# A layer of causal attention and feed-forward on one core: diagonal tiles first, values' bank in rotation, transfers in pieces

## The chip, the core and the metric

One Trainium2 chip; the program runs on one of its cores. The metric is the device time of one execution in microseconds, the median of the runs on one chip; lower is better.

## What is computed

A sequence of 2048 positions, 128 wide, goes through latent attention with 16 heads (8 wide each, latent width 64), a residual and layer norm, a linear layer with weights and inputs rounded to fp8, and a second residual and layer norm. Cut to what matters:

```python
Q = (x @ Wq.T).reshape(b, t, 16, 8)
latent_k, latent_v = x @ Wk_down.T, x @ Wv_down.T
q_lat = einsum('bthd,hdl->bthl', Q, q_to_latent)
logits = einsum('bthl,bsl->bhts', q_lat, latent_k) / sqrt(64)      # causal
attn = softmax(where(causal, logits, -1e30))
heads = einsum('bhtl,hld->bthd', einsum('bhts,bsl->bhtl', attn, latent_v), v_up)
x = layernorm(x + heads.reshape(b, t, 128) @ Wout.T)
x = layernorm(x + fp8(x) @ fp8(ffn_weight).T + ffn_bias)
```

## The kernel before

The queries are cut into 4 chunks of 512. A unit is one chunk and one head, 64 in all; chunk c needs 4(c + 1) key tiles of 128, so units have 4, 8, 12 and 16 tiles and there are 640 tiles. F[u] is the number of unit u's first tile. The last four tiles of a unit are its diagonal ones, where only part of the queries sees the keys.

Float32 is kept by splitting queries and keys into three bf16 parts, 8 rows each, laid out as 72 rows (nine products); three more rows hold the negated maximum, also in three parts, against rows of ones. So a unit's exponents come straight out of the matmul.

Each tile passes TensorE three times. In the **maximum pass** (`max_tile`, L802; matmul L821) scores go to `s_bank`, a ring of four PSUM banks, and VectorE takes their maxima: two full tiles at a time (`reduce_pair`, L1099), diagonal ones singly (L1108 in chunk 0, L1112 elsewhere, with the mask added). When a unit's tiles are done VectorE negates the maximum (L1118), GpSimd splits it (`split_max`, L497), TensorE turns it (`turn_max`, L891, matmul L895) and ScalarE copies it into three rows of `q_aug` (`copy_max`, L700). In the **exponential pass** (`score_tile`, L829; matmul L840) the scores go to one of three banks `t_bank`, and ScalarE writes the exponential to `probs`, a ring of 16 tiles (`exp_tile`, L683). In the **value pass** (`value_tile`, `value_diagonal`; matmul L847) the probabilities meet the values in `o_bank`. The diagonal blocks are masked on GpSimd first (`mask_unit`, L515).

Three heads (a triplet; the last head of a chunk is alone) add up in one `o_bank`. After a triplet ScalarE copies the bank out (`copy_sums`, L689 and L690), TensorE turns it (`turn_sums`, L903 and L905, in float32), ScalarE copies it again (`take_sums`, L696), VectorE inverts the sums (L1138) and GpSimd scales the heads. After a chunk its output projection, norms and linear layer follow in pieces between the tiles of the next chunk (`AFTER` and the tables by it).

Every engine has one queue in order, written out by hand over slots: slot g holds the score tile g, the maximum tiles up to `S_UP_TO[g]`, and the value tile of slot g - 6 (`LAG`). `LEAD`, by chunk, says how many tiles the maxima are ahead; where it rises, odd slots take two maximum tiles. For the first unit of a triplet the value tiles begin three slots late and then come two to a slot (`VALUE_SLOT`, L98), since the one `o_bank` must have been copied. Turns of maxima that find a unit's last value step between 8 slots after their last maximum tile and 3 slots before their use are put there (`HOST`), the others in a slot of their own (`TURN_AT`). The banks `t_bank` go round in the order of claims: score tiles, turned maxima, turned sums and the chunk's later steps all take the next one, and TensorE waits there until the use three claims ago has been read (`claim`, L773).

Queries' and keys' parts of each chunk are stored to DRAM and come back as the 72 rows, for four units at a time (`load_rows`, on the sync queue; 576 KB). Unit 0's rows are copied inside SBUF (`direct_q_rows`, `direct_k_rows`); units 1 to 3 form the first load. The rows of ones of chunks 1 to 3 are copied from chunk 0's, 432 KB each (L427); x is loaded whole, 1 MB (L431).

## Time and profile before

| | us |
|---|---|
| median of 3 runs | 475.17 (474.82 to 476.86) |
| the profiled execution | 476.1 |
| its span, first to last instruction | 474.3 |
| TensorE busy | 435.3 (92%) |
| VectorE busy | 380.7 (80%) |
| ScalarE busy | 384.1 (81%) |
| GpSimd busy | 174.9 (37%) |

PE is TensorE's matmuls, PEld its weight loads, DVE VectorE, ACT ScalarE, POOL GpSimd, SP the sync engine; a q behind the name is the engine's instruction queue. An instruction's time includes its way through the engine, so back to back instructions overlap and a step's cost is the distance to the next one's start. Float32 matmuls run in two passes, so a value tile's four matmuls stand as x8. A bracket at the end of a row says how long the engine had been idle before it and what released it. The granted clock (PEclk) is a share of 2.4 GHz.

### The profile page before, as it was taken

Reading aid. Unit: us, or ns where it says so; the run is one execution under the profiler, and the core shown is the slowest. Engines: PE = TensorE matmul, PEld = TensorE weight load, DVE = VectorE, ACT = ScalarE, POOL = GpSimd, SP = SyncE. Lnnn points to the kernel's source line nnn. Section 1 sums busy time; section 2 is a strip of 40 time slices with the busy share of each in tenths; the row PEclk is TensorE's granted clock in tenths of the full one; section 3 lists DMA queues with packets and bytes.
Section 4 is the critical chain, followed back from the end, with each engine's and each line's share of the span. In section 5 each row is a group of like instructions: output and inputs, shape, how many; then the busy total and the mean of one; then the engine's idle time right before and its main releaser. Section 6 shows DMA issues by size and latency. Waiting matters only on the chain.

```text
span 474.3 us, 25575 instructions
## 1 busy us (share of the span) xinstructions
PE 435.3 (92%) x10948; PEld 289.1 (61%) x10948; DVE 380.7 (80%) x840; ACT 384.1 (81%) x818; POOL 174.9 (37%) x502
## 2 busy tenths in 40 slices
PE   5599898999999999999999999999999999999971
PEld 1366664766676566665666675765665766757550
DVE  4577689799898988888989898889798998988007
ACT  3368787899998868898888887789898898988962
POOL 6245444657856213461612121125325211111101
PEclk9999899999999999999999999999999999999996
DMA  4546223130323200200100101000100000000000
GB/s 136 144 118 169 76 53 102 27 86 5 86 67 83 54 3 4 53 4 3 54 25 24 34 3 53 5 3 3 54 4 3 27 3 3 3 5 3 3 3 22
DMA packets 10684, 19.08 MB, mean 40 GB/s; under 512 B 1531, under 2 KB 7027, under 8 KB 10491
## 3 DMA queue, kind: packets, MB, share of 16 engines
q1 hardware_dynamic: 9988, 16.43, 12.8%
q8 instruction: 86, 1.41, 1.3%
q0 software_dynamic: 224, 0.55, 0.4%
q10 hardware_dynamic: 360, 0.48, 0.4%
q14 instruction: 26, 0.21, 0.1%
HBM read 11.78 MB, written 4.19 MB: 34 GB/s over the span
## 4 chain that ended last, share of the span: by engine, by line
PE 72%; ACT 11%; DVE 7%; issue 4%; DMA 2%; POOL 2%; SPq 1%; ACTq 0%; DVEq 0%; POOLq 0%
PE o_bank L847 22%; PE t_bank L840 22%; PE s_all L821 21%; ACT probs L683 6%; DVE tile_max L1099 4%; ACT q_aug L700 3%; PE t_bank L903 2%; PE t_bank L895 1%; DMA k_aug<-k_parts_dram 1%; PE t_bank L905 1%; ACT more_sums L689 1%; PE t_bank L789 1%; PE t_bank L798 1%; PE t_bank L925 1%; DMA q2l_sb<-in_q2lT 1%
## 5 line engine op out<-in xcount | busy, mean ns | idle before, releaser
L683 ACT ACTIVATE probs<-t_bank 128x512 f32<-128x512 f32 (+3 forms) x640 | 314.1, 534 | 55.5 <-PE t_bank L840 42.8
L840 PE MATMUL t_bank<-q_aug,k_aug 99*32 99x512 bf16 (+3 forms) x2560 | 245.7, 351 | 10.0 <-ACT q_aug L700 5.4
L1099 DVE TENSOR_REDUCE tile_max<-s_all 128x2 f32<-128x1024 f32 x192 | 228.8, 1220 | 27.0 <-PE s_all L821 24.2
L821 PE MATMUL s_all<-k_aug,q_aug 72*32 72x512 bf16 (+3 forms) x2560 | 240.5, 351 | 7.8 <-DMA k_aug<-k_parts_dram 2.5
L847 PE MATMUL o_bank<-probs,v_head 128*32 128x128 f32 x4352 | 224.2, 272 | 1.1 <-POOL probs L515 1.1
L847 PEld LDWEIGHTS o_bank<-probs,v_head 128*32 128x32 f32 x4352 | 143.6, 110 | 52.8 <-POOL probs L515 1.8
L821 PEld LDWEIGHTS s_all<-k_aug,q_aug 72*32 72x32 bf16 x2560 | 76.0, 96 | 41.8 <-DVE tile_max L1099 24.9
L840 PEld LDWEIGHTS t_bank<-q_aug,k_aug 99*32 99x32 bf16 x2560 | 76.5, 95 | 40.3 <-ACT q_aug L700 16.0
L1112 DVE CUSTOM_DVE_ANT_0 masked_scores<-s_all,mask 128x128 bf16<-128x128 f32 x192 | 86.3, 488 | 15.1 <-PE s_all L821 8.4
L515 POOL TENSOR_SCALAR_AFFINE_SELECT probs<-probs 128x512 f32<-128x512 f32 x64 | 40.8, 637 | 53.9 <-ACT probs L683 35.5
L503 POOL CAST max_parts<-neg_max 128x4 bf16<-128x4 f32 x63 | 12.2, 193 | 124.1 <-DVE neg_max L1118 123.5
L1108 DVE TENSOR_REDUCE tile_max<-s_all 128x1 f32<-128x128 f32 (+1 forms) x64 | 29.2, 484 | 16.3 <-PE s_all L825 15.9
L700 ACT ACTIVATE q_aug<-t_bank 3x512 bf16<-3x512 f32 x64 | 37.6, 587 | 5.7 <-PE t_bank L895 4.1
L549 POOL TENSOR_TENSOR heads_q<-turned,inverse 128x96 f32<-128x96 f32 (+1 forms) x23 | 7.8, 338 | 67.4 <-DVE inverse L1138 67.4
L895 PE MATMUL t_bank<-ident_b,max_parts 128*3 128x128 bf16 x256 | 24.9, 219 | 1.9 <-DVE max_parts L1130 1.4
L895 PEld LDWEIGHTS t_bank<-ident_b,max_parts 128*3 128x3 bf16 x256 | 16.9, 84 | 10.9 <-ACT probs L683 2.2
L1138 DVE RECIPROCAL inverse<-turned 128x12 f32<-128x12 f32 (+1 forms) x24 | 5.1, 212 | 21.1 <-ACT turned L696 21.1
L825 PE MATMUL s_all<-mask,ident_b 128*32 128x128 bf16 x256 | 18.4, 229 | 0.0
L495 POOL COPY v_head<-v_all 128x32 f32<-128x32 f32 (+3 forms) x64 | 16.2, 253 | 0.0
L1112 DVE DVE_READ_ACCUMULATOR2_ANT tile_max<- 128x1 f32 x192 | 16.1, 84 | 0.0
L509 POOL TENSOR_TENSOR max_parts<-max_rest,max_parts 128x4 bf16<-128x4 f32 x63 | 13.1, 207 | 5.1
L505 POOL TENSOR_TENSOR max_rest<-neg_max,max_parts 128x4 f32<-128x4 f32 x63 | 12.6, 201 | 5.3
(129 smaller groups left out, 244.9 us busy)
## 6 DMA issues: line engine op xcount, KB each, us to landing
q_aug<-q_parts_dram SPq DMA_DIRECT2D x15, 288.0 KB
k_aug<-k_parts_dram SPq DMA_DIRECT2D x45, 96.0 KB
k_aug<-k_aug SPq DMA_DIRECT2D x3, 432.0 KB
q_parts_dram<-q_parts SPq DMA_DIRECT2D x10, 128.0 KB, 2.6
k_parts_dram<-k_parts SPq DMA_DIRECT2D x10, 128.0 KB, 3.4
xT_sb<-in_xT SPq DMA_DIRECT2D x3, 256.0 KB, 3.6
out<-z SPq DMA_DIRECT2D x3, 256.0 KB, 2.3
xT_sb<-in_xT ACTq DMA_DIRECT2D x1, 256.0 KB, 3.4
```

What stands on the lines that cost most here:

```text
L495: pool.tensor_copy(v_head[:, s, 0:n, b * D:(b + 1) * D], v_all[:, 0:n, h * D:(h + 1) * D]).then_inc(v_ready, 1)
L515: pool.affine_select(out=d, in_=d, compare_op=ALU.is_ge, fill=0.0, base=0, pattern=[[0, BC], [1, BT]], channel_multiplier=-1).then_inc(mas ...
L683: act.activation(probs[:, p + o:p + CW], t_bank[BANK_T[g] % T_RING][:, o:CW], ACT.Exp).then_inc(t_exped, 1)
L700: act.activation(q_aug[MAX_ROW:MAXED, u % Q_RING, :], t_bank[BANK_M[u] % T_RING][TURN_ROW:TURN_ROW + PARTS, :], ACT.Copy).then_inc(max_cop ...
L821: mm = pe.matmul(s_bank[i % S_RING][m:m + COL, 0:w], q_aug[0:ROWS, u % Q_RING, r * BT + m:r * BT + m + COL], keys, start=True, stop=c > 0)
L825: mm = pe.matmul(s_bank[i % S_RING][m:m + COL, w - BT:w], ident_b[:, m:m + COL], mask[:, CW - BT:], start=False, stop=True)
L840: mm = pe.matmul(bank[m:m + COL, o:CW], k_aug[0:MAXED, j // BC, h, j % BC * BT + m:j % BC * BT + m + COL], q_aug[0:MAXED, u % Q_RING, o:CW ...
L847: return pe.matmul(to, v_head[:, v_slot(UNITS[u][1]), g - F[u], :], probs[:, p:p + BT], start=start, stop=stop)
L895: mm = pe.matmul(bank[TURN_ROW:TURN_ROW + PARTS, r * BT:(r + 1) * BT], max_parts[:, u % M_RING, r, 0:PARTS], ident_b[:], start=True, stop= ...
L1099: dve.tensor_reduce(tile_max[:, u % M_RING, r:r + 2, cc], scores, AX.X, ALU.max).then_inc(s_reduced, 1)
L1108: dve.tensor_reduce(tile_max[:, u % M_RING, r, c:c + 1], s_bank[i % S_RING][:, 0:w], AX.X, ALU.max).then_inc(s_reduced, 1)
L1112: dve.tensor_tensor_reduce(masked_scores[:, r % 2, 0:w], s_bank[i % S_RING][:, 0:w], mask[:, CW - w:], 1.0, -3.0e38, ALU.add, ALU.max, til ...
```

## The change

1. A unit's diagonal tiles come first in the exponential and value passes, its full tiles behind them (`key_tile`). The maximum pass keeps its order. The mask runs in slot F+5, the three diagonal value steps in slots F+7 to F+9, the full tiles six slots after their score, one to a slot. Turns of maxima are hosted by the last diagonal step.
2. `LEAD` is 16, 22, 22, 30.
3. `o_bank` joins the score banks: four banks are handed out first come, first served, each with the use that must be read before (`BANK_USES`, `borrow`). Each triplet's sums take one in its first diagonal step and give it back when the next triplet takes its own. ScalarE copies sums behind the exponential and the maximum of the slot, not ahead of them.
4. Unit 1's rows are also copied inside SBUF, by six transfers on GpSimd's queue; the first load has units 2 and 3.
5. The ones are copied in pieces of four heads (108 KB), x is loaded in 16 pieces of 64 KB near their use, with semaphores of their own; the two weights of the end are loaded at slot 42 and not 20, the weights' rounding begins in slot 52 and not 40.

```diff
-    VALUES_END = [F[u + 1] - 1 + LAG + (c == 0 and h % 3 == 0) for u, (c, h) in enumerate(UNITS)]
-    S_RING, T_RING, Q_RING, P_RING, M_RING = 4, 3, 12, 16, 8
-    LEAD = (16, 20, 28, 36)
+    VALUES_END = [F[u + 1] - 1 + LAG for u in range(NU)]
+    DIAGONAL_END = [F[u] + BC - 1 + LAG for u in range(NU)]
+    S_RING, T_BANKS, Q_RING, P_RING, M_RING = 4, 4, 12, 16, 8
+    LEAD = (16, 22, 22, 30)
...
-        hosts = [w for w in range(NU) if w not in HOST and S_LAST_AT[u] + 8 <= VALUES_END[w] <= F[u] - 3]
+        hosts = [w for w in range(NU) if w not in HOST and S_LAST_AT[u] + 8 <= DIAGONAL_END[w] <= F[u] - 3]
...
-    VALUE_SLOT = [F[u] + LAG + (max(j, 3 + j // 2) if h % 3 == 0 else j) for u, (c, h) in enumerate(UNITS) for j in range(SIZE[u])]
-    DIAGONAL_SLOT = [[VALUES_END[u] - 1 + n // 2 if c == 0 and h % 3 == 0
-                      else VALUES_END[u] - DIAGONAL + 1 + n for n in range(DIAGONAL)] for u, (c, h) in enumerate(UNITS)]
+    PV_AT = {g + LAG: g for g in range(NT) if g - F[UNIT_OF[g]] >= BC}
+    DIAGONAL_AT = {DIAGONAL_END[u] - DIAGONAL + 1 + n: (u, n) for u in range(NU) for n in range(DIAGONAL)}
...
-    ONES_AT = {22: 1, 80: 2, 180: 3}
-    TAIL_AT = 20
+    ONES_AT = {first + 4 * n: (c, 4 * n) for c, first in ((1, 24), (2, 84), (3, 184)) for n in range(4)}
+    TAIL_AT = 42
+    X_AT = {first + 4 * b: c * BC + b for c, first in enumerate((46, 150, 330, 500)) for b in range(BC)}
-    WEIGHTS_AT = {40 + 4 * n: n for n in range(9)}
-    LOADS = [(0, 1), (1, 3)] + [(u, 4) for u in range(4, NU, 4)]
+    WEIGHTS_AT = {52 + 4 * n: n for n in range(9)}
+    LOADS = [(0, 1), (1, 1), (2, 2)] + [(u, 4) for u in range(4, NU, 4)]
...
+    def borrow(table, kind, i):
+        bank, before = free.pop(0)
+        table[i] = len(BANK_USES)
+        BANK_USES.append((bank, before))
+        if kind == "o" and i:
+            free.append((BANK_USES[BANK_O[i - 1]][0], ("o", i - 1)))
+        elif kind != "o":
+            free.append((bank, (kind, i)))
...
+        if g in FIRST_VALUES_AT:
+            borrow(BANK_O, "o", FIRST_VALUES_AT[g])
+        if g in COPY_MAX_AT and g not in TURN_AT:
+            borrow(BANK_M, "m", COPY_MAX_AT[g])
+
+    def key_tile(u, j):
+        return BC * UNITS[u][0] + j if j < BC else j - BC
...
-            pool.dma_start(*direct_k_rows(1)).then_inc(rows_direct_pool, 16)
+            pool.dma_start(*direct_k_rows(0, 1)).then_inc(rows_direct_pool[0], 16)
+            for i in range(PARTS):
+                pool.dma_start(*direct_q_rows(1, i)).then_inc(rows_direct_pool[1], 16)
+            for i in range(PARTS):
+                pool.dma_start(*direct_k_rows(1, i)).then_inc(rows_direct_pool[1], 16)
...
-                if F[u + 1] + 1 == g:
+                if F[u] + BC + 1 == g:
                     mask_unit(u)
...
-                if g in COPY_SUMS_AT:
-                    copy_sums(COPY_SUMS_AT[g])
                 if 0 <= g < NT:
                     exp_tile(g)
                 if g in COPY_MAX_AT:
                     copy_max(COPY_MAX_AT[g])
                 if g in VALUES_AT:
                     copy_values(VALUES_AT[g])
+                if g in COPY_SUMS_AT:
+                    copy_sums(COPY_SUMS_AT[g])
...
                 if h % 3 == 0:
-                    pe.wait_ge(sums_copied, 2 * n)
-                if u == 0:
-                    pe.wait_ge(rest_ready, EARLY)
+                    claim(BANK_O[n])
```

## Rows read from the trace of the kernel before

**Rows 1.** Stage table: stretch, length, busy PE PEld DVE ACT POOL (instructions), PEclk, DMA share, GB/s.

```profile
372.80:382.50 9.70, 9.70 (x256) 6.95 (x251) 9.06 (x16) 8.85 (x18) 1.67 (x6) 1.00 0.01 3
```

**Rows 2.** ScalarE in order of time: start, us, line, operation; a triplet changes at 361.

```profile
361.39 0.59 ACT L700 ACTIVATE q_aug<-t_bank 3x512 bf16<-3x512 f32 x1
362.00 0.27 ACT L689 ACTIVATE more_sums<-o_bank 32x128 f32<-32x128 f32 x1
...
372.77 0.59 ACT L700 ACTIVATE q_aug<-t_bank 3x512 bf16<-3x512 f32 x1
```

**Rows 3.** VectorE in order of time, the same stretch.

```profile
377.22 7.34 DVE L1099 TENSOR_REDUCE tile_max<-s_all 128x2 f32<-128x1024 f32 x6 [0.29 <-PE s_all L821]
```

**Rows 4.** TensorE in order of time, at that change of triplet.

```profile
362.03 0.40 PE L840 MATMUL t_bank<-q_aug,k_aug 99*32 99x512 bf16 x4
362.26 0.23 PE L821 MATMUL s_all<-k_aug,q_aug 72*32 72x128 bf16 x4
362.96 0.40 PE L840 MATMUL t_bank<-q_aug,k_aug 99*32 99x512 bf16 x4 [0.47 <-ACT probs L683]
363.44 0.43 PE L903 MATMUL t_bank<-ident_f,sums 128*32 128x128 f32 x8
363.80 0.26 PE L905 MATMUL t_bank<-ident_f,more_sums 32*32 32x32 f32 x8
```

**Rows 5.** Copies of maxima on ScalarE, chunks 1 and 2.

```profile
138.06 0.59 ACT L700 ACTIVATE q_aug<-t_bank 3x512 bf16<-3x512 f32 x1
...
142.72 0.59 ACT L700 ACTIVATE q_aug<-t_bank 3x512 bf16<-3x512 f32 x1
...
148.48 0.59 ACT L700 ACTIVATE q_aug<-t_bank 3x512 bf16<-3x512 f32 x1
...
255.07 0.59 ACT L700 ACTIVATE q_aug<-t_bank 3x512 bf16<-3x512 f32 x1
...
262.24 0.59 ACT L700 ACTIVATE q_aug<-t_bank 3x512 bf16<-3x512 f32 x1
...
271.02 0.59 ACT L700 ACTIVATE q_aug<-t_bank 3x512 bf16<-3x512 f32 x1
```

**Rows 6.** The same copies, entering chunk 2.

```profile
158.64 0.59 ACT L700 ACTIVATE q_aug<-t_bank 3x512 bf16<-3x512 f32 x1
...
177.51 0.59 ACT L700 ACTIVATE q_aug<-t_bank 3x512 bf16<-3x512 f32 x1
```

**Rows 7.** The start in order of time, and the landing of one transfer.

```profile
11.14 0.69 DVE L1055 TENSOR_TENSOR k_parts<-rest,k_parts 128x512 bf16<-128x512 f32 x1
...
11.40 0.53 POOL L466 DMA_DIRECT2D k_parts_dram<-k_parts  x1
...
12.13 0.59 POOL L479 DMA_DIRECT2D k_aug<-k_parts  x1 [0.19 <-issue]
...
18.91 0.38 PE L895 MATMUL t_bank<-ident_b,max_parts 128*3 128x128 bf16 x4 [1.41 <-DVE max_parts L1130]
...
21.75 0.24 PE L821 MATMUL s_all<-k_aug,q_aug 72*32 72x128 bf16 x4 [2.46 <-DMA k_aug<-k_parts_dram]
...
k_aug<-k_parts POOLq DMA_DIRECT2D x1, 24.0 KB, 2.6
```

**Rows 8.** Stage table, four short stretches of the first 80 us.

```profile
22.30:26.00 3.70, 3.70 (x84) 2.68 (x80) 2.09 (x7) 1.41 (x3) 0.94 (x5) 0.54 0.83 172
47.30:49.10 1.80, 0.02 (x3) 0.00 (x0) 0.04 (x1) 0.51 (x2) 1.05 (x6) 1.00 0.50 155
50.00:53.20 3.20, 3.20 (x60) 1.72 (x55) 1.70 (x4) 3.09 (x9) 1.52 (x6) 0.50 0.30 84
72.00:80.00 8.00, 6.81 (x160) 3.91 (x156) 7.14 (x25) 5.86 (x15) 2.31 (x8) 1.00 0.52 137
```

**Rows 9.** The end in order of time, two operations.

```profile
456.70 0.64 POOL L515 TENSOR_SCALAR_AFFINE_SELECT probs<-probs 128x512 f32<-128x512 f32 x1 [2.67 <-ACT probs L683]
...
457.39 0.86 PE L847 MATMUL o_bank<-probs,v_head 128*32 128x128 f32 x20 [0.65 <-POOL probs L515]
```

More of the change, by code:

```diff
@@ L142, in postln_block_kernel @@
+    FIRST_VALUES_AT = {}
+    for n, (c, t) in enumerate(TRIPLETS):
+        u = c * H + 3 * t
+        FIRST_VALUES_AT[DIAGONAL_END[u] - DIAGONAL + 1] = n
     for g in SLOTS:
         if 0 <= g < NT:
-            BANK_T[g] = len(BANKS)
-            BANKS.append(("t", g))
-        if g in COPY_MAX_AT:
-            BANK_M[COPY_MAX_AT[g]] = len(BANKS)
-            BANKS.append(("m", COPY_MAX_AT[g]))
+            borrow(BANK_T, "t", g)
+        if g in TURN_AT:
+            borrow(BANK_M, "m", TURN_AT[g])
@@ L312, in postln_block_kernel @@
         out_ready = sem("out_ready")
+        x_loaded = [sem(f"x_loaded{c}") for c in range(NC)]
         rows_direct = sem("rows_direct")
-        rows_direct_pool = sem("rows_direct_pool")
+        rows_direct_pool = [sem(f"rows_direct_pool{u}") for u in range(2)]
         ones_copied = [sem(f"ones_copied{c}") for c in range(NC)]
@@ L399, in load_rows @@
                 sp.dma_start(q_aug[0:ROWS, s:s + k, :],
-                             q_rows.broadcast_to([PARTS * D, PARTS, k * CW])).then_inc(rows_loaded[(n - 1) % 4], 16)
-                for i in range(1 if n == 1 else PARTS):
-                    sp.dma_start(*k_rows(n, i)).then_inc(rows_loaded[(n - 1) % 4], 16)
+                             q_rows.broadcast_to([PARTS * D, PARTS, k * CW])).then_inc(rows_loaded[(n - 2) % 4], 16)
+                for i in range(1 if n == 2 else PARTS):
+                    sp.dma_start(*k_rows(n, i)).then_inc(rows_loaded[(n - 2) % 4], 16)
             def store_out(c):
@@ L417, in _ @@
             sp.dma_start(k_dram[0, :, 2, :, :].rearrange("d h t -> h d t"), k_parts[:, 0, 2, :]).then_inc(last_parts_stored, 16)
-            for n in range(1, 4):
+            for n in range(2, 5):
                 load_rows(n)
@@ L434, in _ @@
                         store_part(PARTS_AT[g - 14], i)
-                for n in range(4, len(LOADS)):
+                for n in range(5, len(LOADS)):
                     if F[LOADS[n][0] + 4 - Q_RING] + 1 == g:
@@ L835, in score_tile @@
                     if h == 0 and c > 0:
[L836 to L837 removed]
+                        pe.wait_ge(ones_copied[c], 64)
+                o = j * BT if j < BC else 0
+                t = key_tile(u, j)
                 bank = claim(BANK_T[g])
                 for m in range(0, BT, COL):
[L840 removed]
+                    mm = pe.matmul(bank[m:m + COL, o:CW], k_aug[0:MAXED, t // BC, h, t % BC * BT + m:t % BC * BT + m + COL],
                                    q_aug[0:MAXED, u % Q_RING, o:CW], start=True, stop=True)
@@ L846, in value_piece, with sums_bank @@
                 p = g % P_RING * CW + q * BT
-                return pe.matmul(to, v_head[:, v_slot(UNITS[u][1]), g - F[u], :], probs[:, p:p + BT], start=start, stop=stop)
+                return pe.matmul(to, v_head[:, v_slot(UNITS[u][1]), key_tile(u, g - F[u]), :], probs[:, p:p + BT], start=start, stop=stop)
+            def sums_bank(u):
+                c, h = UNITS[u]
+                return used_bank(BANK_O[c * 6 + h // 3])
             def own_piece(g, q):
@@ L1018, in _ @@
                         max_tile(i)
-                for i in range(max(g - LAG - BC, 0), min(g + 1, NT)):
-                    u = UNIT_OF[i]
-                    if VALUE_SLOT[i] == g and i - F[u] < BC * UNITS[u][0]:
-                        value_tile(i)
-                for u in range(NU):
-                    for step in range(DIAGONAL):
-                        if DIAGONAL_SLOT[u][step] == g:
-                            value_diagonal(u, step)
+                if g in PV_AT:
+                    value_tile(PV_AT[g])
+                if g in DIAGONAL_AT:
+                    value_diagonal(*DIAGONAL_AT[g])
             pe.wait_ge(heads_scaled, len(TRIPLETS))
```

127 lines of the change are left out of this document (59 added, 68 removed).

## The prediction, made before the changed kernel ran

> **What bounds the kernel now.** I read the table of stages first, then one unit of the last chunk on each engine, then the places where the unit's rhythm breaks. A unit is one head of one chunk; in the last chunk it has 16 tiles. In the plain stretch between two copies of maxima TensorE is busy for all 9.70 us, while VectorE has 9.06 and ScalarE 8.85 [rows 1]. So an undisturbed unit costs TensorE's own work, 9.70 us, and VectorE stands close behind: six double reductions take 7.34 us, 0.61 us a tile, with 0.29 us idle ahead of them [rows 3]. No edit takes a matmul away, so nothing of these 9.70 us can go. What can go lies where the rhythm breaks, in five places, priced in turn.
>
> **1. The change of triplet.** Every third head the sums leave PSUM. The unit with that change takes 11.38 us (372.77 - 361.39) [rows 2], 1.68 more than the plain one; in chunk 2 it is 8.78 against 7.17, 1.61 more, in chunk 1 5.76 against 4.66, 1.10 more [rows 5]. The turning of the sums itself is TensorE work, 363.44 to 364.06, 0.62 us [rows 4], and it stays. The rest, 1.06, 0.99 and 0.48 us, is waiting. Its cause stands in ScalarE's order: the copy of a maximum (at 361.39, 0.59) and the copies of the sums (the first at 362.00, 0.27) follow one another directly [rows 2], so the exponentials behind them come late and the next score tile waits 0.47 us for one [rows 4]. Two more things crowd there: the first value tiles of a triplet are held back three slots and then issued two to a slot, since the only values' bank has to be copied first.
>
> After the change the copies of the sums stand in slot F+6 (F is the unit's first slot), the copy of a maximum in slot F+9, and the values are one tile a slot, as a new bank is claimed in slot F+7. That removes the pile of 0.59 and two copies and the held-back tiles. It adds two things. The claim in slot F+7 takes a score bank, so the score tiles behind it wait for exponentials one tile nearer: a score tile moves TensorE on by some 0.22 us (362.03 to 362.26) [rows 4], a maximum tile and a value tile by as much, so a slot is 0.66 and two are 1.32; against that stand 0.22 for the score, 0.18 by which its matmuls' 0.40 outlast that [rows 4], and some 0.6 for the exponential, as for the other copies of 512 columns: 1.0. That fits. And in slot F+9 the turn of the sums and the turn of a maximum now meet. From the start of score F+9 TensorE needs 0.22 + 0.62 + 0.22 + 0.22 + 0.2 = 1.48 us; ScalarE can then copy the maximum (0.59) and behind it the turned sums (of the size of the other copies, 0.27), with 0.18 until the last matmul is through: 2.5 us; TensorE wants that bank for score F+11 at 1.48 + 0.66 = 2.14. So I keep a wait of **0.35 us**. Its bounds: 0, if the banks give enough slack, and 1.65, the old wait of 1.06 and one exponential (some 0.6) on top, if the shorter ring makes TensorE wait a tile more. I take 0.35 since the plain unit, which has the same turn and copy of a maximum, shows no wait [rows 1]. Saved at each change: 0.71 in chunk 3, 0.64 in chunk 2, 0.13 in chunk 1; for chunk 0 the mean of the last two, 0.4. Four in each chunk lie clear of other breaks: 2.8 + 2.6 + 0.5 + 1.6 = **7.5 us**.
>
> **2. How far the maxima run ahead.** LEAD goes from 16, 20, 28, 36 tiles to 16, 22, 22, 30. Where it rises, every second slot takes two maximum tiles, and VectorE at 0.61 a tile needs 0.92 a slot. Entering chunk 2 it rises by 8 before, which is 16 slots at 0.92 against 7.17 / 12 = 0.60 [rows 3, 5], 5.1 us; the 20 slots there take 18.87 us (177.51 - 158.64) [rows 6] where 20 plain ones and a change of triplet take 11.95 + 1.61, which agrees (5.3). That rise is gone. Entering chunk 1 it is 6 tiles and not 4: 4 slots more at 0.92 against 4.66 / 8 = 0.58: 1.35 back. At the end six more slots carry a maximum tile of 0.22 on TensorE, 1.3 in all; ScalarE's exponentials run beside it and hide part, I take half: 0.6 back. The maxima of chunk 2 are then turned 3 slots ahead of their use and not 7, those of chunk 3 7 and not 11; three slots are what chunk 1 has before, whose plain unit is even [rows 5]. Sum **3.1 us**. Its ends: 1 (the maxima of the first two units of chunk 3 are now ready only one slot ahead, where chunk 2's were, and TensorE waits up to 1 us for each) and 4.
>
> **3. The start.** Unit 1's rows go through DRAM now, and TensorE stands 2.46 us for them, to 21.75 [rows 7]. After the change GpSimd copies them straight from SBUF: six transfers behind the one that is issued at 12.13 for 0.59 us; at 0.6 each the last goes out at 15.7 and, at 2.6 to land, is there at 18.3 [rows 7]. Ahead of it TensorE has the turn of unit 0's maxima, 18.91 to 19.29 [rows 7]. So unit 1 starts at 19.3 and not 21.75: **2.5 us**. GpSimd's clearing of the value tiles moves by six issues, 3.5 us; the first user comes behind unit 1's score tiles, later still, and hides it. The next load carries two units and not three, so unit 2's rows come no later. After the gap TensorE's clock fell to the lower of its two levels, 1.2 GHz, for nearly all of 22.3 to 26.0 (0.54 granted, TensorE busy throughout) [rows 8]; at 2.4 GHz that stretch would be 1.8 us shorter. I count none of it, since a gap of 1.4 us ahead of 18.91 remains [rows 7]; it widens the range.
>
> **4. The stop at 47 us.** From 47.3 to 49.1 TensorE does 0.02 us of work in the middle of a score tile, and the DMA engines are busy for half of it; then TensorE runs 3.2 us at the lower level of its clock, 1.2 GHz (0.50 granted) [rows 8]. Ahead of it the queue put out, back to back, the rows of four units (576 KB), x whole (1 MB), two weights and a 432 KB copy of the ones: 2.2 MB. My reading, not shown by any row: the engine's own instructions come late behind these. A burst of a load and ones together, 1.0 MB, stands at 72 to 80 us, and there TensorE is busy 6.81 of 8 us at 2.4 GHz throughout [rows 8]. After the change the largest burst is the load with three quarters of the ones, 0.9 MB. So I take the 1.8 us as gone, and of the 1.6 us that the lower level costs (half of 3.2) half, 0.8, as VectorE follows close: **2.6 us**, between 0 and 3.4.
>
> The pieces themselves (12 copies of ones for 3, 16 of x for 1) go out on the sync queue, which stands idle between loads; the last piece for chunk 1 goes out in slot 36 and is used in slot 64, x of chunk 0 by slot 58 and 89, and the weights that VectorE waits for in slot 52 follow the load of slot 33. I cost them at nothing; were the weights late, VectorE and all maxima behind it would stand.
>
> **5. The end.** The last four tiles are diagonal ones now, so the mask (0.64) and the 20 matmul passes behind it (0.86) stand on the chain [rows 9]. With full tiles last, one value tile is left, 8 of 20 passes, 0.34. The same tiles run on ScalarE in another order, which costs nothing but some 0.1 for a longer last exponential: 0.64 + 0.52 - 0.1 = 1.1, and the change of triplet just ahead of it saves its 0.7: **1.8 us**. The mask that moves to the head of each unit keeps its distance of two slots to its first user.
>
> **Sum.** 7.5 + 3.1 + 2.5 + 2.6 + 1.8 = 17.5 us. The profiled execution took 476.1 us with a span of 474.3; so 456.8 for the span, 458.6 for that run. The median of the three runs is 475.17, 0.9 below the profiled one: 457.7, which I give.
>
> **The rivals.**
> (a) The shared ring makes new waits: **slower**. Place: slots F+7 to F+11 of each first unit of a triplet. Price: at the bound of 1.65 a change, against 0.82 on average before (1.06, 0.99, 0.48 and, for chunk 0, the mean of the last two, 0.74), 24 times 0.83 = 19.9 us, which outweighs the other terms' 10.0: 485. It decides from a wait of about 1.25 us a change on. For it: the copy of the turned sums stands behind a copy of a maximum. Against: TensorE's own additional work there (0.62 + 0.2) nearly covers ScalarE's (0.59 + 0.27).
> (b) The maxima come late: chunks 2 and 3 leave 8 slots between the last maximum tile and its turn, before 10. At 0.3 us for each of 32 units 9.6 us are lost: 467. Against: chunk 1 has 8 slots before, and its plain unit takes 4.66 [rows 5], close to its matmuls.
> (c) The transfers bring nothing: unit 1's rows are late on GpSimd, or the stop at 47 us comes back elsewhere. Terms 3 and 4 fall away: 462.8. For the first half: GpSimd shares VectorE's hours. At 11.40 it issued a transfer in 0.53 us beside a VectorE subtraction of two SBUF operands at 11.14 [rows 7], no longer than the others. The Trainium skill's page SBUF - State Buffer, in "Who interferes with whom", says that a GpSimd-issued transfer can stand still while VectorE holds the port they share, and that only some VectorE forms take it wholly; by it each of the six issues could wait out one such operation, 6 times 0.69 = 4.1 us by that subtraction's length, and the rows would come at 22.4, no sooner than now: 460.2. The row shows no such wait, so this half gets 0.04, the other 0.11.
> (d) The changes of triplet cost nothing beyond the 0.62, and the start keeps the upper clock: 24 times 0.35 and 1.8, 10.2 less: 447.5.
> (e) The change does not do what it says: VectorE, with 0.6 us less than TensorE in a unit [rows 1], takes over as the bound in each chunk, and most of the waits come back under its name: about 474.
>
> **How the numbers follow.** Forecast 0.45, (a) 0.08, (b) 0.12, (c) 0.15, (d) 0.16, (e) 0.04. A measurement of this kernel can tell about 0.5%, 2.4 us, from no change. Faster: forecast, (b), (c), (d), 0.88; same: (e), 0.04; slower: (a), 0.08. The range goes from (d) to a little over (b), 447 to 469; it leaves out (a), (e) and the tails.
>
> **What would show it.** Unit times of 9.7 and, with a change of triplet, 10.7 in chunk 3 (7.2 and 8.1 in chunk 2); no two-a-slot stretch in the first 16 slots of chunk 2; unit 1's maxima from 19.3; no empty stretch of TensorE near 47; no mask between the last exponential and the last values. It is wrong if TensorE's waits for exponentials or copies grow where a triplet begins, if TensorE waits for split maxima, or if a plain unit takes longer than now.

## The result and the profile after

The changed kernel takes 473.5 us (median of 16 runs, 471.3 to 475.3) against 475.3 for the kernel before in the same sessions: a ratio of 0.995, 95% interval 0.993 to 0.997. That is faster by half a per cent where 457.7 was forecast, with a range of 447 to 469. The prediction was wrong: of 17.5 us some 2 came.

The page of the changed kernel, its span, TensorE's busy time, the queue that brings instructions, and the costliest line of TensorE (busy time, mean ns of one, idle time ahead of it and what ended most of that):

```profile
span 472.1 us, 25603 instructions
PE 428.7 (91%) x10948; PEld 297.1 (63%) x10948; DVE 385.1 (82%) x840; ACT 388.5 (82%) x818; POOL 177.2 (38%) x508
q8 instruction: 86, 1.41, 1.3%
L865 PE MATMUL t_bank<-q_aug,k_aug 99*32 99x512 bf16 (+3 forms) x2560 | 250.3, 350 | 17.5 <-ACT turned L718 9.2
```

Lines have moved with the change: in the changed kernel L865 is a score tile, L872 a value tile, L920 the turn of a maximum, L928 and L930 that of the sums, and on ScalarE L705 is the exponential, L722 the copy of a maximum and L718 the copy of the turned sums. The last row has the main cause already: score tiles stand 17.5 us, 9.2 of it for the copy of the turned sums (L718), a wait that TensorE's list of before does not have.

To see where time goes, take the start of the exponential of the same tile in each profile, counted off in ScalarE's order of time (tile 0, 64 and 384 are shown), and subtract. Rows of the kernel before, and then of the changed one:

```profile
25.09 0.59 ACT L683 ACTIVATE probs<-t_bank 128x512 f32<-128x512 f32 x1
...
74.12 0.60 ACT L683 ACTIVATE probs<-t_bank 128x512 f32<-128x512 f32 x1 [0.56 <-PE t_bank L840]
...
290.54 0.60 ACT L683 ACTIVATE probs<-t_bank 128x512 f32<-128x512 f32 x1 [0.57 <-PE t_bank L840]
```

```profile
21.55 0.59 ACT L705 ACTIVATE probs<-t_bank 128x512 f32<-128x512 f32 x1
...
72.32 0.60 ACT L705 ACTIVATE probs<-t_bank 128x512 f32<-128x512 f32 x1 [0.56 <-PE t_bank L865]
...
289.75 0.60 ACT L705 ACTIVATE probs<-t_bank 128x512 f32<-128x512 f32 x1 [0.56 <-PE t_bank L865]
```

The changed kernel is 3.54 us ahead at tile 0, 1.80 at tile 64, 0.79 at tile 384. All stretches (minus is faster; the last column is experiment 1, below):

| slots | what lies there | forecast | after - before | experiment 1 - before |
|---|---|---|---|---|
| start to 32 | start, stop at 47 us | -5.1 | -2.6 | -3.7 |
| 32 to 64 | changes of triplet, chunk 0 | -1.6 | +0.8 | -1.3 |
| 64 to 80 | maxima further ahead, chunk 1 | +1.35 | +1.1 | +1.1 |
| 80 to 192 | changes, chunk 1 | -0.5 | +3.1 | +0.6 |
| 192 to 216 | entry of chunk 2 | -5.1 | -2.4 | -2.7 |
| 216 to 384 | changes, chunk 2 | -2.6 | -0.8 | -3.1 |
| 384 to 416 | entry of chunk 3 | 0 | +0.7 | +0.7 |
| 416 to 592 | changes, chunk 3 | -2.8 | -2.0 | -3.6 |
| 592 to last tile | maxima at the end | +0.6 | +0.5 | +0.5 |
| behind the last tile | end | -1.8 | -0.7 | -0.7 |
| sum | | -17.5 | -2.25 | -12.2 |

Four places hold nearly all of the miss: the changes of triplet (7.5 forecast to come off, 1.1 added: 0.8 + 3.1 - 0.8 - 2.0), the entry of chunk 2, the start with the stop, and the end.

**The change of triplet.** ScalarE in the changed kernel: three units of chunk 0 with a change between the first two rows, then a change in chunk 1, then in chunk 3.

```profile
50.06 0.59 ACT L722 ACTIVATE q_aug<-t_bank 3x512 bf16<-3x512 f32 x1 [0.42 <-PE t_bank L920]
...
58.65 0.59 ACT L722 ACTIVATE q_aug<-t_bank 3x512 bf16<-3x512 f32 x1 [0.42 <-PE t_bank L920]
...
147.20 0.59 ACT L722 ACTIVATE q_aug<-t_bank 3x512 bf16<-3x512 f32 x1 [0.83 <-PE t_bank L920]
147.81 0.28 ACT L718 ACTIVATE turned<-t_bank 128x128 f32<-128x128 f32 x1
...
353.15 0.59 ACT L722 ACTIVATE q_aug<-t_bank 3x512 bf16<-3x512 f32 x1
...
363.38 0.59 ACT L722 ACTIVATE q_aug<-t_bank 3x512 bf16<-3x512 f32 x1 [0.36 <-PE t_bank L920]
363.99 0.28 ACT L718 ACTIVATE turned<-t_bank 128x128 f32<-128x128 f32 x1
...
373.82 0.59 ACT L722 ACTIVATE q_aug<-t_bank 3x512 bf16<-3x512 f32 x1
...
383.51 0.59 ACT L722 ACTIVATE q_aug<-t_bank 3x512 bf16<-3x512 f32 x1
```

TensorE at those two changes:

```profile
148.14 0.24 PE L865 MATMUL t_bank<-q_aug,k_aug 99*32 99x128 bf16 x4 [0.49 <-ACT turned L718]
...
362.13 0.40 PE L928 MATMUL t_bank<-ident_f,sums 128*32 128x128 f32 x8
...
362.88 0.22 PE L920 MATMUL t_bank<-ident_b,max_parts 128*3 128x128 bf16 x1
...
364.32 0.40 PE L865 MATMUL t_bank<-q_aug,k_aug 99*32 99x512 bf16 x4 [0.39 <-ACT turned L718]
```

TensorE turns the sums at 362.13 and the maximum at 362.88. ScalarE copies in the other order: it stands 0.36 us idle for the turn of the maximum, copies that, and only then the sums, which have long been ready. TensorE wants the sums' bank first. So the pair holds up score tile F+11 by 0.39 us in chunk 3 and 0.49 in chunk 1, where ScalarE stood 0.83. Three units of chunk 3 take 30.36 us (383.51 - 353.15); before they took 30.78 (11.38 + 2 times 9.70) [rows 1, 2].

### The profile page after: what moved, and what is told of

The parts are those of the page before. It is cut to its first block, busy times and chain, and to the rows that moved or that the text cites. A ratio compares the mean times of both kernels' runs of the same rounds, so it can differ in the third digit from the quotient of the medians.

```text
span 472.1 us, 25603 instructions
## 1 busy us (share of the span) xinstructions
PE 428.7 (91%) x10948; PEld 297.1 (63%) x10948; DVE 385.1 (82%) x840; ACT 388.5 (82%) x818; POOL 177.2 (38%) x508
## 3 DMA queue, kind: packets, MB, share of 16 engines
q8 instruction: 86, 1.41, 1.3%
## 4 chain that ended last, share of the span: by engine, by line
PE 68%; ACT 11%; DVE 10%; issue 6%; DMA 2%; POOL 1%; SPq 1%; ACTq 0%; DVEq 0%; POOLq 0%
PE t_bank L865 23%; PE s_all L845 20%; PE t_bank L872 19%; ACT probs L705 7%; DVE tile_max L1120 6%; ACT q_aug L722 2%; PE t_bank L928 1%; ACT turned L718 1%; PE t_bank L930 1%; PE t_bank L920 1%; DVE masked_scores L1133 1%; DMA k_parts_dram<-k_parts 1%; PE t_bank L811 1%; DMA q2l_sb<-in_q2lT 1%; DMA k_aug<-k_parts_dram 1%
## 5 line engine op out<-in xcount | busy, mean ns | idle before, releaser
L705 ACT ACTIVATE probs<-t_bank 128x512 f32<-128x512 f32 (+3 forms) x640 | 320.3, 534 | 47.4 <-PE t_bank L865 29.9
L865 PE MATMUL t_bank<-q_aug,k_aug 99*32 99x512 bf16 (+3 forms) x2560 | 250.3, 350 | 17.5 <-ACT turned L718 9.2
L1120 DVE TENSOR_REDUCE tile_max<-s_all 128x2 f32<-128x1024 f32 x192 | 231.7, 1222 | 26.9 <-PE s_all L845 19.7
L845 PE MATMUL s_all<-k_aug,q_aug 72*32 72x512 bf16 (+3 forms) x2560 | 245.1, 349 | 4.5 <-DVE tile_max L1120 1.7
L872 PE MATMUL t_bank<-probs,v_head 128*32 128x128 f32 x4352 | 240.2, 272 | 1.3 <-POOL probs L537 0.7
L872 PEld LDWEIGHTS t_bank<-probs,v_head 128*32 128x32 f32 x4352 | 151.3, 110 | 59.0 <-issue 4.1
L865 PEld LDWEIGHTS t_bank<-q_aug,k_aug 99*32 99x32 bf16 x2560 | 81.2, 94 | 44.9 <-ACT turned L718 13.9
L845 PEld LDWEIGHTS s_all<-k_aug,q_aug 72*32 72x32 bf16 x2560 | 78.8, 96 | 26.9 <-DVE tile_max L1120 15.3
L722 ACT ACTIVATE q_aug<-t_bank 3x512 bf16<-3x512 f32 x64 | 37.6, 587 | 10.7 <-PE t_bank L920 9.6
L920 PE MATMUL t_bank<-ident_b,max_parts 128*3 128x128 bf16 x256 | 24.9, 218 | 2.7 <-DVE max_parts L1151 1.4
L920 PEld LDWEIGHTS t_bank<-ident_b,max_parts 128*3 128x3 bf16 x256 | 17.1, 84 | 10.5 <-issue 3.1
L1159 DVE RECIPROCAL inverse<-turned 128x12 f32<-128x12 f32 (+1 forms) x24 | 5.2, 217 | 18.5 <-ACT turned L718 18.1
L849 PE MATMUL s_all<-mask,ident_b 128*32 128x128 bf16 x256 | 16.2, 220 | 0.0
```

Source lines behind the costliest of these rows:

```text
L705: act.activation(probs[:, p + o:p + CW], used_bank(BANK_T[g])[:, o:CW], ACT.Exp).then_inc(t_exped, 1)
L722: act.activation(q_aug[MAX_ROW:MAXED, u % Q_RING, :], used_bank(BANK_M[u])[TURN_ROW:TURN_ROW + PARTS, :], ACT.Copy).then_inc(max_copied, 1)
L845: mm = pe.matmul(s_bank[i % S_RING][m:m + COL, 0:w], q_aug[0:ROWS, u % Q_RING, r * BT + m:r * BT + m + COL], keys, start=True, stop=c > 0)
L849: mm = pe.matmul(s_bank[i % S_RING][m:m + COL, w - BT:w], ident_b[:, m:m + COL], mask[:, CW - BT:], start=False, stop=True)
L865: mm = pe.matmul(bank[m:m + COL, o:CW], k_aug[0:MAXED, t // BC, h, t % BC * BT + m:t % BC * BT + m + COL], q_aug[0:MAXED, u % Q_RING, o:CW ...
L872: return pe.matmul(to, v_head[:, v_slot(UNITS[u][1]), key_tile(u, g - F[u]), :], probs[:, p:p + BT], start=start, stop=stop)
```

## The experiments

Each is one edit, run beside the kernel before on the same chip; ratios are to that kernel, with a 95% interval.

**1. The copies in the other order.**

```diff
+                if g in TURN_SUMS_AT:
+                    take_sums(TURN_SUMS_AT[g])
                 if g in COPY_MAX_AT:
                     copy_max(COPY_MAX_AT[g])
...
-                if g in TURN_SUMS_AT:
-                    take_sums(TURN_SUMS_AT[g])
```

> The changed kernel with one thing moved: ScalarE copies the turned sums ahead of the copy of a maximum in the slot where both stand, no longer behind it. Theory S (the miss lies in the order on ScalarE: the turned sums sit in a bank that TensorE wants back first, and their copy waits for the turn of a maximum that TensorE issues later): the three-unit stretch with a change of triplet falls from 30.4 us to about 30.0 in chunk 3, and from 16.3 to about 15.1 in chunk 1; over 24 changes 8 to 12 us go, so 462 to 466 us. Rival R (the ring is a bank short once the values' bank is taken out of it, whatever the order of the copies): the waits move from the turned sums to the exponentials, and the time stays within 2.5 us of the changed kernel's 473.5.

463.9 us, ratio 0.973 (0.970 to 0.976), 9.6 us less than the changed kernel by the medians. The page's row of the score tiles; then ScalarE's copies: two with three units of chunk 0 between them, and the change in chunk 3 from the first to the last of three units:

```profile
L865 PE MATMUL t_bank<-q_aug,k_aug 99*32 99x512 bf16 (+3 forms) x2560 | 257.0, 349 | 7.3 <-ACT q_aug L722 5.0
```

```profile
48.97 0.59 ACT L722 ACTIVATE q_aug<-t_bank 3x512 bf16<-3x512 f32 x1 [0.26 <-PE t_bank L920]
...
56.53 0.59 ACT L722 ACTIVATE q_aug<-t_bank 3x512 bf16<-3x512 f32 x1 [0.26 <-PE t_bank L920]
...
344.92 0.59 ACT L722 ACTIVATE q_aug<-t_bank 3x512 bf16<-3x512 f32 x1
...
354.69 0.27 ACT L718 ACTIVATE turned<-t_bank 128x128 f32<-128x128 f32 x1
355.15 0.59 ACT L722 ACTIVATE q_aug<-t_bank 3x512 bf16<-3x512 f32 x1 [0.19 <-PE t_bank L920]
...
374.71 0.59 ACT L722 ACTIVATE q_aug<-t_bank 3x512 bf16<-3x512 f32 x1
```

Idle time ahead of score tiles falls from 17.5 to 7.3 us, and the copy of the sums is no longer what ends it. Three units of chunk 3 take 29.79 us (374.71 - 344.92) after 30.36; three of chunk 0 take 7.56 (56.53 - 48.97) after 8.59 (58.65 - 50.06). Theory S is shown: the wait came from the order of two copies on ScalarE. What the ring itself is worth, experiment 8 tells.

**2. The sums turned two slots later,** so that the two don't meet.

```diff
-    TURN_SUMS_AT = {g + 4: n for n, g in enumerate(SUMS_AT)}
-    INVERT_AT = {g + 6: n for n, g in enumerate(SUMS_AT)}
-    SCALE_AT = {g + 7: n for n, g in enumerate(SUMS_AT)}
+    TURN_SUMS_AT = {g + 6: n for n, g in enumerate(SUMS_AT)}
+    INVERT_AT = {g + 8: n for n, g in enumerate(SUMS_AT)}
+    SCALE_AT = {g + 9: n for n, g in enumerate(SUMS_AT)}
```

> The changed kernel with the turning of the sums two slots later (F+11 in place of F+9 of the next unit; its inversion and scaling two slots later too), so that it no longer falls in the slot of a maximum's turn and copy. Theory S (the meeting of the two in one slot makes the wait): 8 to 12 us go as with the other order of the copies, 462 to 466 us. Rival R (the shared ring is a bank short around the change, wherever the turn stands): within 2.5 us of 473.5.

467.6 us, ratio 0.980 (0.978 to 0.983): 6.0 less than the changed kernel, not 8 to 12. The list of TensorE's waits has a new line (total us, times, longest):

```profile
PE t_bank L928 <- ACT q_aug L722: 3.2, 12, 0.4
```

Two slots on, the turn of the sums itself claims a bank of the ring that the copy of the maximum has only just left. The meeting is gone, but the distance in the ring counts as well as the slot.

**3. LEAD as before.**

```diff
-    LEAD = (16, 22, 22, 30)
+    LEAD = (16, 20, 28, 36)
```

> The changed kernel with the maxima 16, 20, 28 and 36 tiles ahead, as before the change. My prediction's step 2 says that the change of LEAD is worth 3.1 us, so 476.6 without it. The theory from the changed kernel's trace says that it is worth about nothing (-0.5 to +1 us: the first 24 slots of chunk 2 gained 2.4 and not 5.1, and the entry of chunk 1, that of chunk 3 and the end gave back 1.1, 1.0 and 0.8): 472.5 to 474.5, with the first 24 slots of chunk 2 longer by 2 to 5 us, and those three places shorter.

474.3 us, ratio 0.996 (0.994 to 0.999), 0.8 more than the changed kernel by the medians, which such a measurement can't tell from nothing. The first 24 slots of chunk 2 take 21.7 us (159.20 to 180.88 in its profile) against 18.9 (162.18 to 181.07): 2.8, not 5.1. The two programs differ in nothing before slot 64, and yet this profile is 2.1 us ahead there, by the stops of the start (experiment 11); from slot 64 on it is 3.5 us slower, 1.7 of it one such stop at 341 us. So LEAD was worth about 1 by the medians and 1.9 by the profiles with that stop left out, not 3.1.

**4. Transfers whole,** on the changed kernel.

```diff
-    ONES_AT = {first + 4 * n: (c, 4 * n) for c, first in ((1, 24), (2, 84), (3, 184)) for n in range(4)}
-    TAIL_AT = 42
-    X_AT = {first + 4 * b: c * BC + b for c, first in enumerate((46, 150, 330, 500)) for b in range(BC)}
+    ONES_AT = {22: 1, 80: 2, 180: 3}
+    TAIL_AT = 20
...
-                    sp.dma_start(x_sb[:, b, :], x[b * BT:(b + 1) * BT, :]).then_inc(x_loaded[b // BC], 16)
+                    sp.dma_start(x_sb[:], x.rearrange("(b p) e -> p b e", p=BT)).then_inc(x_loaded[0], 16)
```

> The changed kernel with the transfers of before: the ones of a chunk in one piece, x whole, and output weights and x at slot 20, the weights' conversion at slot 40. My prediction's step 4 says 2.6 us more, 476.1. Theory I (TensorE stops where its own instructions come late behind a burst of transfers): a stop of 1 us or more near 45 us of the span, and slots 28 to 40 lose 2 to 3 us; the later slots keep that loss. Rival: the stops at 26.5 and 31.5 us of the changed kernel come from something else than transfers, are the same here, and the time stays at 473.5 with no stop near 45 us.

474.4 us, ratio 0.996 (0.994 to 0.999), 0.9 more, within what can be told. The stop is back, in the middle of a tile (three of its four matmuls ahead of it, one behind):

```profile
45.71 0.29 PE L842 MATMUL s_all<-k_aug,q_aug 72*32 72x256 bf16 x3
47.56 0.27 PE L842 MATMUL s_all<-k_aug,q_aug 72*32 72x256 bf16 x1 [1.56 <-issue]
```

Slots 28 to 32 lose 1.7 us by it, and later slots give 1.0 back. So the pieces do what step 4 said, and are worth about 1 by the medians, not 2.6.

**5. The start as before,** on experiment 1 (GpSimd's six transfers and the splitting of the first load taken back).

```diff
-    LOADS = [(0, 1), (1, 1), (2, 2)] + [(u, 4) for u in range(4, NU, 4)]
+    LOADS = [(0, 1), (1, 3)] + [(u, 4) for u in range(4, NU, 4)]
...
-            for i in range(PARTS):
-                pool.dma_start(*direct_q_rows(1, i)).then_inc(rows_direct_pool[1], 16)
-            for i in range(PARTS):
-                pool.dma_start(*direct_k_rows(1, i)).then_inc(rows_direct_pool[1], 16)
```

> Experiment 1's kernel (463.9 us) with the start of before: unit 1's rows come through DRAM with those of units 2 and 3, in one load of three units, and GpSimd issues none of them. My prediction's step 3 says 2.5 us more, 466.4. Theory I (TensorE starts 3.2 us sooner, but its own instructions do not come sooner, so that stops in slots 4 to 12 give most of it back): the first score tile 3.2 us later, the lead down to about 2 us by slot 12, and 0.5 to 2 us more at the end, 464.4 to 465.9.

465.9 us, ratio 0.979 (0.976 to 0.982): 2.0 more by the medians, 3.0 by the ratios (0.979 - 0.973, of 476). The first exponential comes 2.8 us later, that of slot 12 2.3, of slot 32 1.65, and the last one 1.7. My 2.5 lies within; the two expectations lie too close to be told apart.

**6. A burst that nobody reads,** on experiment 1.

```diff
+                if g == 250:
+                    sp.wait_ge(t_ready, 250)
+                    for i in range(3):
+                        sp.dma_start(dump[i], x).then_inc(dumped, 16)
```

> Experiment 1's kernel (463.9 us) with three transfers of 1 MB more, x from DRAM to a scratch array in DRAM, issued by the sync queue at slot 250 in the middle of chunk 2; nothing reads the copy. Theory I (TensorE's instructions come by the same DMA engines and are late behind a burst): TensorE stops in the middle of chunk 2, near 195 to 215 us, for 1 us or more at a time, with no wait for a tile at its side, 2 to 6 us in all: 466 to 470. Rival: the stops near 27, 33 and 47 us come from data that TensorE waits for; nothing waits for this copy, so chunk 2 takes what it took and the time stays within 1 us of 463.9.

468.1 us, ratio 0.982 (0.980 to 0.985), 4.2 more by the medians. TensorE in order of time, and the table of stages (columns as in [rows 1]):

```profile
200.78 0.40 PE L852 MATMUL s_all<-k_aug,q_aug 72*32 72x512 bf16 x2
204.15 0.39 PE L852 MATMUL s_all<-k_aug,q_aug 72*32 72x512 bf16 x2 [2.97 <-issue]
```

```profile
194.00:202.00 8.00, 7.17 (x191) 5.01 (x182) 6.81 (x13) 7.22 (x15) 6.10 (x15) 1.00 1.00 346
202.00:210.00 8.00, 5.86 (x131) 5.38 (x135) 3.17 (x9) 4.16 (x8) 1.17 (x1) 0.79 0.15 53
```

The same stretches of experiment 1:

```profile
194.00:202.00 8.00, 7.73 (x212) 5.80 (x212) 7.05 (x14) 6.92 (x15) 7.31 (x20) 1.00 0.04 9
202.00:210.00 8.00, 7.79 (x213) 5.45 (x204) 7.08 (x14) 7.33 (x17) 2.53 (x6) 1.00 0.02 4
```

For these 8 us the DMA engines are busy throughout, and TensorE stops 2.97 us between the second and third matmul of one tile, which wait for nothing that the program gives them; then its granted clock falls to 0.79, part of the stretch at the lower level, 1.2 GHz. Slots 252 to 264 take 12.1 us and not 7.9. That a burst alone stops TensorE is shown. TensorE's own rows do not name what it waits for, but the queue q8, which brings its instructions, shows it. In experiment 1 it brings a block every 5.0 us by the median. Queues between 192.8 and 201.6 us (packets, MB, share of the 16 engines), in experiment 6, which has no block there, and in experiment 1, which has two:

```profile
q1 hardware_dynamic: 76, 2.46, 81.9%
```

```profile
q1 hardware_dynamic: 104, 0.26, 12.8%
q8 instruction: 2, 0.03, 1.7%
```

In experiment 6 the next block starts at 201.74 and has landed at 202.87; TensorE goes on 1.28 us later, at 204.15. So theory I holds: the burst held up a block of instructions. The stops at 47 us fit, as TensorE went on 1.2 us behind the landing of a block in the kernel before (47.90, 49.11) and 1.3 in experiment 4 (46.28, 47.56).

**7. The load of units 8 to 11 behind slot 4,** on experiment 1.

```diff
-            for n in range(2, 5):
+            for n in range(2, 4):
                 load_rows(n)
...
+                if g == 4:
+                    sp.wait_ge(t_ready, 4)
+                    load_rows(4)
```

> Experiment 1's kernel (463.9 us) with the load of units 8 to 11 (0.58 MB, needed from slot 15 on) issued behind slot 4's score tile and not at once behind that of units 4 to 7. Theory I: the second stop of TensorE near 31 to 33 us, which lies behind this load, goes or shrinks, and slots 8 to 12 gain up to 1 us: 462.9 to 463.9. Rival: the stops in slots 4 to 12 do not hang on this load: same slots, same steps, same time.

464.2 us, ratio 0.974 (0.972 to 0.977): no change. The stop did not shrink, and slots 4 to 12 took 9.3 us where experiment 1 took 8.6. But it settles little, because slot 4's score tile comes so early that the load went out at 22.64 us, only 1.4 us later than experiment 1's 21.26.

**8. The values' bank kept to itself,** on experiment 1.

```diff
-    free = [(0, ("w", 0)), (1, ("w", 1)), (2, ("q", 2)), (3, ("q", 3))]
+    free = [(0, ("w", 0)), (1, ("w", 1)), (2, ("q", 2))]
...
-        bank, before = free.pop(0)
+        bank, before = (3, ("o", i - 1) if i else ("q", 3)) if kind == "o" else free.pop(0)
```

> Experiment 1's kernel (463.9 us) with the values' bank kept to itself: the values of a triplet claim the same fourth bank each time, as soon as the copies of the last sums have emptied it, and score tiles and turns share the other three at all times, as before the change; the diagonal tiles stay first and the values one a slot. Theory S (what costs at a change of triplet is the order of the copies; the ring of four gives one bank of slack for three of four slots): the wait for the emptied bank stands in slot F+7, and a ring of three holds up the slots with a maximum's turn: 1 to 4 us more, 465 to 468. Rival (the shared ring itself is what made new waits): this kernel is faster than 463.9 by 1 us or more.

470.2 us, ratio 0.989 (0.986 to 0.992): 6.4 us more than experiment 1 by the medians. Sharing the ring is worth that, more than the 1 to 4 expected, and does not make waits of its own. The waits of TensorE's weight loads show where:

```profile
PEld t_bank L870 <- issue: 22.4, 24, 1.6
```

24 times, once a change, the weight load of a triplet's first value stands, 0.93 us on the mean; the value matmuls stand 11.3 us in all, 19 times.

**9. The rest of a chunk twelve slots later,** on experiment 1, to see what the entry of chunk 2 is made of.

```diff
-    TURN_HEADS_AT = {SUMS_AT[6 * c + 5] + 12: c for c in range(NC - 1)}
-    AFTER = [SUMS_AT[6 * c + 5] + 16 for c in range(NC - 1)]
+    TURN_HEADS_AT = {SUMS_AT[6 * c + 5] + 24: c for c in range(NC - 1)}
+    AFTER = [SUMS_AT[6 * c + 5] + 28 for c in range(NC - 1)]
```

> Experiment 1's kernel (463.9 us) with the rest of a chunk's work (turning the heads, the output projection and all behind it) twelve slots later: the turn of the heads 24 and not 12 slots behind the chunk's last values, the projection 28 and not 16. My prediction's step 2 put the excess of the first slots of chunk 2 (5.1 us) down to the maxima running further ahead. Theory W (some 2.7 us of it are this work: turn 0.87, projection 0.88, a wait of 0.87 behind it): slots 192 to 216 fall from 18.5 us to about 15.8, slots 216 to 228 rise from 7.5 to about 10, and the time stays within 1.5 us of 463.9. Rival L (the excess belongs to the maxima): slots 192 to 216 keep their 18.5 us.

Slots 192 to 216 fall from 18.5 to 16.5 us and 216 to 228 rise from 7.5 to 9.5: 2.0 of the 2.7 us moved with that work, and theory W holds. In experiment 1 TensorE does it in these rows (turn of the heads, projection, and the wait for the bank behind it; the groups take 0.87 and 0.88 until the next tile):

```profile
167.84 1.05 PE L939 MATMUL t_bank<-ident_f,heads_q 128*32 128x128 f32 x32
...
171.12 1.06 PE L950 MATMUL t_bank<-wout_sb,heads_t 128*32 128x128 f32 x32
...
174.00 0.40 PE L865 MATMUL t_bank<-q_aug,k_aug 99*32 99x512 bf16 x4 [0.87 <-ACT z L734]
```

The time was not the same, though: 467.7 us, ratio 0.982 (0.979 to 0.985), 3.8 more. Slots 136 to 152 alone lost 4.3, behind one wait of TensorE for the mask of a unit's diagonal tiles, which GpSimd reaches only behind chunk 0's bias and the last part of chunk 3's queries. The wait is 2.83 us, and in the 3.55 us behind it the granted clock is 0.56, nearly all at the lower level. GpSimd's rows, then TensorE's:

```profile
123.91 1.70 POOL L597 TENSOR_TENSOR y<-y,bias_sb 128x128 f32<-128x128 f32 x4
125.56 1.15 POOL L560 TENSOR_TENSOR q_parts<-rest,q_parts 128x512 bf16<-128x512 f32 x1
126.67 0.64 POOL L537 TENSOR_SCALAR_AFFINE_SELECT probs<-probs 128x512 f32<-128x512 f32 x1
```

```profile
127.45 0.43 PE L872 MATMUL t_bank<-probs,v_head 128*32 128x128 f32 x8 [2.83 <-POOL probs L537]
```

With the diagonal tiles first, the mask has two slots to its user and no more, and any pile on GpSimd becomes TensorE's wait.

**10. The maxima's rise into chunk 3 three units earlier,** on experiment 1.

```diff
-        S_UP_TO[g] = min(NT, max(S_UP_TO[g - 1], min(g + 1 + LEAD[UNITS[UNIT_OF[g]][0]], S_UP_TO[g - 1] + 1 + g % 2)))
+        S_UP_TO[g] = min(NT, max(S_UP_TO[g - 1], min(g + 1 + (LEAD[3] if g >= 348 else LEAD[UNITS[UNIT_OF[g]][0]]), S_UP_TO[g - 1] + 1 + g % 2)))
```

> Experiment 1's kernel (463.9 us) with the 30 tiles of lead of chunk 3 taken from slot 348 on, three units before chunk 3 begins, so that the maxima of its first two units are turned several slots before their use. Theory T (TensorE stands 0.92 and 0.76 us at slots 384 and 400 for the copies of maxima that come in the slot before): both waits go, the extra maximum tiles cost the same in slots 348 to 364 as before in 384 to 400, and the time falls by 1 to 2 us, to 462 to 463. Rival: the extra maximum tiles are dearer in chunk 2, where VectorE has less room, and the time stays at 463.9 or rises by up to 1 us.

462.0 us, ratio 0.970 (0.967 to 0.973), 1.9 less than experiment 1 by the medians. Slots 348 to 384 take 3.0 us more (26.3 and not 23.4), 384 to 416 4.7 less (21.6 and not 26.3). In experiment 1 these two waits stood there:

```profile
280.92 0.40 PE L865 MATMUL t_bank<-q_aug,k_aug 99*32 99x512 bf16 x4 [0.92 <-ACT q_aug L722]
...
295.75 0.40 PE L865 MATMUL t_bank<-q_aug,k_aug 99*32 99x512 bf16 x4 [0.76 <-ACT q_aug L722]
```

Their sum, 1.7, is what the two stretches gain together.

**11. The same load behind slot 9, and six stores behind slot 14,** on experiment 10.

```diff
-            for n in range(2, 5):
+            for n in range(2, 4):
                 load_rows(n)
...
-                if g == 6:
+                if g == 9:
+                    sp.wait_ge(t_ready, 9)
+                    load_rows(4)
+                if g == 14:
+                    sp.wait_ge(t_ready, 14)
                     for i in range(PARTS):
                         store_part(2, i)
                         store_part(3, i)
```

> Experiment 10's kernel (462.0 us) with the transfers of the start spread: the load of units 8 to 11 goes out behind slot 9's score tile, and the six stores of chunk 1's parts (128 KB each), which followed it at once, behind slot 14's. Between about 22 and 30 us of the span the sync queue then issues nothing (in experiment 10's kernel 11 transfers, 22.1 to 28.6 us). Theory I (the stops in slots 4 to 12 come from TensorE's instructions that are late behind these transfers): slots 4 to 12 take about 7.5 us, as in the kernel before, and not the 8.6 to 9.9 us of experiments 1, 7 and 10; one stop may come in slots 12 to 18 instead; the time falls by 0 to 2 us, to 460 to 462. Rival (the stops have another cause): slots 4 to 12 still take 8.3 us or more.

461.0 us, ratio 0.969 (0.965 to 0.974), 1.0 less than experiment 10 by the medians, which can't be told from nothing. Slots 4 to 12 take 8.6 us, more than the 7.5 that I expected and more than the 8.3 from which on the rival holds. TensorE, first in the changed kernel, then in experiment 11:

```profile
27.48 0.24 PE L865 MATMUL t_bank<-q_aug,k_aug 99*32 99x128 bf16 x4 [1.02 <-issue]
...
32.78 0.27 PE L920 MATMUL t_bank<-ident_b,max_parts 128*3 128x128 bf16 x2 [1.24 <-issue]
```

```profile
27.16 0.24 PE L869 MATMUL t_bank<-q_aug,k_aug 99*32 99x128 bf16 x4 [0.53 <-issue]
...
31.91 0.27 PE L924 MATMUL t_bank<-ident_b,max_parts 128*3 128x128 bf16 x2 [0.70 <-issue]
```

Both stops are there, at the same two places of the program, 1.23 us together after 2.26, although the sync queue issued nothing between 22.0 and 28.8 us. The place is fixed: counted in the trace, the second stop stands ahead of the 471st matmul, and its length is 1.24 us in the changed kernel, 0.46 in experiment 1, 0.97 in 2 and 7, 1.25 in 10, 0.70 here, and 0.2 in 3 and 8, whose transfers of the start are those of experiment 1. The first stands ahead of the 345th, 126 matmuls and as many weight loads earlier, which is one block of instructions (86 blocks for 21,896 of both are 255 each). And at both stops TensorE goes on 1.3 to 1.5 us behind the landing of a block: at 27.48 and 32.78 us in the changed kernel, with landings at 25.99 and 31.39, at 27.16 and 31.91 here, with landings at 25.81 and 30.55. So these stops are late blocks too, but the transfers moved here are not shown to make them late, as the lengths vary with the same transfers. What sets the landing stays open, and the gain of this kernel over experiment 10 with it. This is the fastest kernel of the study, 15.0 us below the kernel before.

## Why the prediction was wrong, step by step

**Step 1, the change of triplet, failed,** and with it most of the sum. It named the right place ("the copy of the turned sums stands behind a copy of a maximum") and in chunk 3 even the right wait (0.35, measured 0.39). What failed is "I keep a wait of 0.35 us" for all chunks. It was worked out from full tiles at 0.66 us a slot and carried to chunks 0 and 1, whose tiles are shorter and whose ScalarE then stands for the turn of the maximum (0.42 and 0.83 us) before it can copy anything; slots 32 to 64 lost 0.8 us and 80 to 192 lost 3.1. And the one wait was taken as the whole price: the exponentials queued behind the pair came late too, so chunk 3's three units shrank by 0.42 us and not 0.71. With the order mended, chunks 2 and 3 gain 3.1 and 3.6, more than the 2.6 and 2.8 forecast, and chunk 0 1.3 of its 1.6; chunk 1 still loses 0.6 where 0.5 was to come off, and no experiment takes that apart. Elsewhere the gain was there and was given back two slots later.

**Step 2, LEAD, failed in its largest term.** "5.1 us" at the entry of chunk 2 was the excess of slots in which the turn of the heads, the projection and a second change of triplet also run; experiment 9 moves 2.0 us away with the first two, and 2.4 came. That sum and excess agreed (5.1 and 5.3) was chance: the stretch had not been searched for other work. Its lower bound, a wait for the maxima of the first two units of chunk 3, came true instead (0.92 and 0.76 us). The entry of chunk 1 (1.35, measured 1.1) and the end (0.6, measured 0.5) held.

**Step 3, the start, held in size** (2.5; experiment 5 gives 2.0 to 3.0). GpSimd issued faster than I had it (0.56 us each), and unit 1's maxima follow the turn of unit 0's at once, so the first exponential is 3.5 us sooner. The lower clock of before (0.54 granted from 22.3 to 26.0 us) is gone too, at 1.00 from 20 to 36 us; the step's 1.8 us for it is 1.7 by the row (0.46 of 3.70). But TensorE then waits 0.62 us for unit 2's rows (to 21.82) and meets the two stops of experiment 11, which the step did not foresee, and slots 4 to 12 give 2.1 us back (9.6 and not 7.5). In the changed kernel's POOL rows:

```profile
12.59 1.68 POOL L499 DMA_DIRECT2D q_aug<-q_parts  x3
14.22 1.69 POOL L501 DMA_DIRECT2D k_aug<-k_parts  x3
```

VectorE ran its subtractions beside them (at 13.55 and 14.16, 0.69 us each) and no issue took longer for it, so this half of rival (c) falls. The Trainium skill's rule in SBUF - State Buffer, "Who interferes with whom", that a GpSimd-issued transfer can stand while VectorE holds the shared port, is not seen in these rows. The same section counts `tensor_tensor`, the form of these subtractions, among those that did not stall a transfer, and the rows agree; so (c)'s 4.1 us took its length from a form that does not stall.

**Step 4, the stop, was right in kind and too large:** 1.7 us in its slots and about 1 in the end (experiment 4). What the 0.8 for the lower clock came to is not shown apart. Before, 49.1 to 53.2 us had 0.59 granted; the changed kernel has 1.00 in these slots, and so has experiment 4, although its stop is back. Slots 32 to 36 take 3.4 us and not 4.0 in both, but a change of triplet lies in them too.

**Step 5, the end:** the mask's part held. From the end of the last exponential to the end of the program the time fell from 17.7 to 16.6 us, 1.0 where 1.1 was forecast (0.7 from its start, as it is a full tile now). The 0.7 of the last change of triplet can't be seen: the last slots lost what step 2 said and no more.

**The rivals.** (a) was right in its mechanism for chunks 0 and 1, with the wrong price and the wrong owner: the ring did not cost (experiment 8: without it 6.4 us more), the copying order did. (b) came only for two units. (c) came in part, as new stops. (d) came in part: the start keeps the upper clock, and with the order mended the changes of chunks 2 and 3 gain 3.1 and 3.6, between the forecast's 2.6 and 2.8 and the 4.0 and 4.2 of (d). (e)'s time came, by another way: VectorE is not the bound, as a plain unit still takes 9.69 us (383.51 - 373.82) and TensorE is busy in all of them.
